# Attention and experts on one core: row maxima cut like the scores and issued a slot ahead, weighted values taken two units at a time

## The chip, the cores and the metric

One Trainium2 chip. The program runs on eight cores, each with one batch element of its own and the same weights; the cores exchange nothing. The metric is the device time in microseconds of the slowest core. Before the change it is 315.44 us (median of three runs, 315.2 to 318.0).

## The reference

```python
x = x + tanh(g_xattn[0]) * attention(layernorm(x), ctx_1024)   # x: (8, 256, 128), ctx: (8, 1601, 128)
x = x + tanh(g_ffn[0])   * experts(layernorm(x))
# attention: 16 heads of 64; q (scaled by 1/8), k, v with biases
scores = einsum('bqhf,bkhf->bhqk', q, k)
probs  = softmax(scores)
out    = einsum('bqhf,hfd->bqd', einsum('bhqk,bkhf->bqhf', probs, v), Wo) + bo
# experts: one shared and 7 routed, hidden size 352, silu(x@wg) * (x@wu) @ wd, top 2 of 7 by a sigmoid router
```

Everything is float32.

## The kernel before, in words

The sixteen heads are taken as eight **pairs** `j` (two heads of 64 fill the 128 partitions). The 1601 context positions are cut into seven **units** `u` for the scores: six of two 128-row tiles and a last one of 65 rows. One step of the main loop, a **slot** (j, u), is one unit of one pair.

Products that need more than the engine's reduced format are split in a high and a low part (`ctxT`, `kT`, `qT`, `xnT`, the weights): ScalarE (ACT) writes the high part out of PSUM, VectorE (DVE) writes the difference, and TensorE (PE) makes three passes, `PASSES`. All four compute engines run hand-written instruction streams that wait on semaphores; nothing reorders them.

What a slot (j, u) does before the change:

- **scores(j, u)** on PE: the transposed scores of both heads in two banks. A first matmul lays down minus the row maxima (`mrow`, L967), twelve more add k·q (L973). ACT takes the exponentials from there (L473) into `probs`, a ring of 4 units. POOL (GpSimd) adds the units up to the denominators `den` (L384 to L395), DVE in the last pair.
- **maxima(j+1, i)** on PE (L945): the scores of the *next* pair in plain layout, only for their row maxima. They are made in 8 chunks i (4 chunks of about 402 keys × 2 query tiles), each in two banks (one a head). DVE reduces each bank (`chunk_maximum`, L606), then `row_maximum` (L614). `MAX_IN` puts chunk 0 in slot 1, chunks 1 and 2 in slot 2, 3 and 4 in slot 3, 5 and 6 in slot 4, 7 in slot 5. **transpose_maxima(j+1)** (L952) in slot 6 turns the maxima on PE, and DVE copies them to `mrow` (`maximum_rows`, L618); scores(j+1, 0) wait for that at once.
- **weighted_values(j, u−1)** on PE (L991): probabilities of the unit before times values, into the one bank `PV`.
- **small jobs**: queries and the first two key chunks of pair j+1 in slot 0, the other key chunks in slots 1 and 2 (L880, copies L448/L453 on ACT and L593/L599 on DVE); in slot 2 the denominators (L1002) and the projection (L1011) of pair j−1; values of the next four heads (L880, copy L459) in slots 3 to 6; in pairs 2 to 5 one expert's weights are split in slot 3 and one in slot 5 (`expert_hi` on ACT L485/L486, `expert_lo` on DVE L653/L654).

PSUM is handed out in rings whose order `bank_order` fixes: five `R` banks for scores and maxima (two per job) and two `W` banks for the small jobs. A job waits until the job 5 (or 2) places before it in its ring has been read: `r_for`, `w_for`, `freed_by`. `maxima` and `scores` take both their banks before their first matmul.

Before the loop stands a **prologue**: loads, layer norm, transposes of the context in four groups (L906), the keys, maxima and values of pair 0. After the loop come the second layer norm and the experts.

Of the kernel before, what the change touches and what calls it, by code (L numbers as in the profile page):

```python
# [27 lines left out]
CHUNKS = [(0, 402, 402), (402, 402, 402), (804, 400, 400), (1204, SKE - 1204, SK - 1204)]  # L28
# [9 lines left out]
NMAX = NC * QT  # L38
# [12 lines left out]

MAX_IN = {1: (0,), 2: (1, 2), 3: (3, 4), 4: (5, 6), 5: (7,)}
EXPERT_IN = {(j, u): 2 * (j - 2) + (u == 5) for j in range(2, 6) for u in (3, 5)}


def value_group(j, u):

    if u < 3 or j // 2 + 1 >= H // QH:
        return None
    g = u - 3 if j % 2 == 0 else u + 1  # L60
    return (j // 2 + 1, g) if g < NV else None


def small_jobs(j, u):

    jobs = []
    if j + 1 < NP:
        if u == 0:
            jobs += [("q", j + 1), ("K", j + 1, 0), ("K", j + 1, 1)]
        if u in (1, 2):  # L70
            jobs.append(("K", j + 1, u + 1))
    if u == 2 and j:
        jobs += [("den", j - 1), ("o", j - 1)]
    if value_group(j, u):
# [12 lines left out]

def bank_order():

    jobs = list(FIRST)  # L90
    for j in range(NP):
        for u in range(NU):
            jobs.append(("S", j, u))
            if j + 1 < NP:
                jobs += [("M", j + 1, i) for i in MAX_IN.get(u, ())]
            jobs += small_jobs(j, u)
# [17 lines left out]
def build(nc, x, ctx, g_xattn, g_ffn, Wq, bq, Wk, bk, Wv, bv, Wo, bo,  # L114
# [48 lines left out]
    qT = sb("qT", [P, 2, 2, SQ], F32R, attn_only)  # L163
    cmax = sb("cmax", [P, 2, QT, 2, NC], F32, attn_only)
# [78 lines left out]
    def freed_by(key):  # L243
# [4 lines left out]
        if kind == "M":  # L248
            return max_done, 2 * (NMAX * key[1] + key[2]) + key[3] + 1
# [173 lines left out]
    def _(act):  # L423
# [69 lines left out]
        queries_hi(0)  # L493
        keys_hi(0, 0)
        for g in range(1, 4):
            context_hi(g)
            keys_hi(0, g)
        for g in range(NV):
            copy_values(0, g)

        for j in range(NP):
            for u in range(NU):
                exponentials(j, u)
                if u == 0 and j:
# [4 lines left out]
                if j + 1 < NP:  # L509
                    if u == 0:  # L510
                        queries_hi(j + 1)
                        keys_hi(j + 1, 0)
                        keys_hi(j + 1, 1)
                    if u in (1, 2):
                        keys_hi(j + 1, u + 1)
                if value_group(j, u):
                    copy_values(*value_group(j, u))
# [37 lines left out]
    def _(dve):  # L555
# [138 lines left out]
        for i in range(4, NMAX):
            chunk_maximum(0, i)
        row_maximum(0)
        maximum_rows(0)

        for j in range(NP):
            for u in range(NU):  # L700
                if j == NP - 1 and u >= 2:
                    add_last_probabilities(u - 1)
                if j + 1 < NP:
                    for i in MAX_IN.get(u, ()):
                        chunk_maximum(j + 1, i)
# [493 lines left out]
```

## Time and profile before

| | before |
|---|---|
| median of the runs | 315.44 us |
| the profiled execution: time, span | 314.54 us, 312.7 us |
| spans of the eight cores | 309.1 to 312.7 us |
| granted TensorE clock, mean of each core | 0.922 to 0.945 |
| busy share of the span: PE, DVE, ACT, POOL | 83%, 55%, 42%, 41% |
| first scores of pair 0 / pair 7 / first expert matmul | 35.0 / 256.3 / 281.2 us |

The span is that of the slowest core, from its first to its last instruction; the time has another 1.8 us around it. All rows below are of core 0. In a row of the timeline the first number is the start, the second the duration of the merged group, and the brackets say how long the engine sat idle before it and what released it. Matmuls overlap their predecessor's end, so the cost of a group is best read from its start to the start of the next.

### The profile page before, as it was taken

The page shows a single profiled execution, that of the slowest core. Times are in us where ns is not written, and L with a number is a line of the kernel's source. Part 1 is how long each engine was busy: PE and PEld are TensorE (multiplying, and loading weights), DVE is VectorE, ACT ScalarE, POOL GpSimd, SP SyncE. Part 2 cuts the span into 40 slices and gives each one's busy share as a digit, 9 for nine tenths or more (in the row PEclk, how much of TensorE's full clock was granted, in tenths as well). Part 3 has the DMA queues.
Part 4 walks back from the last instruction along what each step waited for, and adds up shares of the span by engine and source line. Part 5 has one row for each costly group of instructions (what it writes and reads, how often), then busy time and mean ns, then how long its engine had stood idle before and what let it go on. Part 6 is the DMA issues. An engine that isn't in the chain of part 4 may idle for free.

```text
span 312.7 us, 5376 instructions; the slowest of 8 cores (309.1 to 312.7 us)
## 1 busy us (share of the span) xinstructions
PE 258.1 (83%) x2003; PEld 190.3 (61%) x2003; DVE 171.0 (55%) x356; ACT 130.8 (42%) x258; POOL 126.9 (41%) x92
## 2 busy tenths in 40 slices
PE   5849898887988877987779877987689789989996
PEld 4626665665655655665446645665356557589995
DVE  2374356236526574356735584366725633746975
ACT  2312553463345244524434243524434224506673
POOL 5491065794673436054524436145516380000000
PEclk9956999999999999599968998799959999979999
DMA  5860000000050012100220022000000000000000
GB/s 141 222 98 2 0 3 0 1 2 1 2 138 2 0 48 59 33 2 0 71 70 2 1 63 66 12 2 0 0 2 0 2 0 3 0 2 1 2 2 17
DMA packets 11368, 8.39 MB, mean 27 GB/s; under 512 B 1534, under 2 KB 10960, under 8 KB 11344
## 3 DMA queue, kind: packets, MB, share of 16 engines
q1 hardware_dynamic: 11024, 7.92, 10.1%
q8 instruction: 17, 0.28, 0.4%
q10 hardware_dynamic: 320, 0.14, 0.2%
q14 instruction: 7, 0.06, 0.1%
HBM read 7.92 MB, written 0.13 MB: 26 GB/s over the span
## 4 chain that ended last, share of the span: by engine, by line
PE 64%; DVE 18%; ACT 8%; issue 4%; POOL 3%; DMA 1%; ACTq 0%; DVEq 0%
PE W L880 14%; PE PV L991 13%; PE R L973 11%; PE R L967 7%; PE R L1119 5%; PE R L945 4%; DVE cmax L606 4%; DVE w_spare L654 4%; PE W L1011 3%; POOL den L387 3%; DVE w_spare L653 3%; ACT probs L473 2%; PE PV L1022 2%; DVE kT L599 2%; ACT kT L453 2%
## 5 line engine op out<-in xcount | busy, mean ns | idle before, releaser
L387 POOL TENSOR_TENSOR den<-den,probs 128x1024 f32<-128x1024 f32 x28 | 66.4, 2370 | 64.2 <-ACT probs L473 64.0
L473 ACT ACTIVATE probs<-R 128x512 f32<-128x512 f32 (+1 forms) x112 | 57.2, 562 | 77.9 <-PE R L973 77.8
L606 DVE TENSOR_REDUCE cmax<-R 128x1 f32<-128x402 f32 (+2 forms) x128 | 66.7, 568 | 15.5 <-PE R L945 14.4
L991 PE MATMUL PV<-probs,vs 128*64 128x256 f32 (+1 forms) x416 | 58.9, 402 | 0.1
L973 PE MATMUL R<-qT,kT 64*128 64x256 f32 (+1 forms) x624 | 48.7, 288 | 0.0
L973 PEld LDWEIGHTS R<-qT,kT 64*128 64x128 f32 (+1 forms) x624 | 47.2, 193 | 2.0
L967 PE MATMUL R<-mrow,ones_r 64*128 64x512 f32 (+1 forms) x112 | 27.9, 492 | 18.6 <-DVE mrow L618 13.7
L384 POOL TENSOR_TENSOR den<-probs 128x1024 f32<-128x1024 f32 x7 | 16.7, 2382 | 56.0 <-ACT probs L473 56.0
L599 DVE SCALAR_TENSOR_TENSOR kT<-W,bcol,kT 128x402 fp32r<-128x402 f32 (+2 forms) x32 | 20.3, 634 | 34.7 <-ACT kT L453 34.6
L880 PE MATMUL W<-ctxT,wk_s 128*128 128x402 f32 (+2 forms) x96 | 31.0, 441 | 9.7 <-DVE ctxT L588 6.5
L945 PE MATMUL R<-kT,qT 64*128 64x402 f32 (+2 forms) x128 | 25.7, 397 | 14.5 <-DVE cmax L606 9.5
L991 PEld LDWEIGHTS PV<-probs,vs 128*64 128x64 f32 (+1 forms) x416 | 25.3, 138 | 17.6 <-issue 6.5
L453 ACT ACTIVATE kT<-W,bcol 128x402 fp32r<-128x402 f32 (+2 forms) x32 | 19.1, 597 | 36.8 <-PE W L880 36.8
L459 ACT ACTIVATE vs<-W 128x512 f32<-128x512 f32 (+1 forms) x28 | 15.9, 567 | 36.4 <-PE W L880 36.2
L880 PEld LDWEIGHTS W<-ctxT,wk_s 128*128 128x128 f32 x96 | 19.4, 234 | 19.1 <-issue 12.6
L967 PEld LDWEIGHTS R<-mrow,ones_r 64*128 64x128 f32 (+1 forms) x112 | 10.8, 184 | 31.6 <-issue 27.3
L880 PE MATMUL W<-wv_s,ctxT 128*128 128x256 f32 (+1 forms) x156 | 26.8, 309 | 0.5 <-ACT vs L459 0.5
L880 PEld LDWEIGHTS W<-wv_s,ctxT 128*128 128x128 f32 (+1 forms) x156 | 21.0, 195 | 10.0 <-issue 9.2
L945 PEld LDWEIGHTS R<-kT,qT 64*128 64x128 f32 x128 | 13.1, 193 | 21.3 <-issue 13.3
L593 DVE SCALAR_TENSOR_TENSOR qT<-W,bcol,qT 128x256 fp32r<-128x256 f32 x8 | 3.9, 484 | 28.4 <-ACT qT L448 28.4
L653 DVE TENSOR_TENSOR w_spare<-w_raw,w_spare 128x960 fp32r<-128x960 f32 x7 | 8.6, 1233 | 16.0 <-ACT w_spare L486 16.0
L1119 PE MATMUL R<-xnT,w_spare 128*128 128x256 f32 (+1 forms) x102 | 13.2, 279 | 0.0
(136 smaller groups left out, 293.0 us busy)
## 6 DMA issues: line engine op xcount, KB each, us to landing
w_raw<-in_L_ffn_routed_gate SPq DMA_DIRECT2D x7, 176.0 KB, 2.4
w_raw<-in_L_ffn_routed_up SPq DMA_DIRECT2D x7, 176.0 KB, 2.5
wo<-in_L_xattn_Wo SPq DMA_DIRECT2D x2, 512.0 KB, 9.8
w_raw<-in_L_ffn_routed_down SPq DMA_DIRECT2D x14, 64.0 KB, 2.3
ctx_raw<-in_ctx SPq DMA_DIRECT2D x3, 256.0 KB, 6.0
wq_raw<-in_L_xattn_Wq SPq DMA_DIRECT2D x1, 448.0 KB, 8.5
wk_raw<-in_L_xattn_Wk SPq DMA_DIRECT2D x1, 448.0 KB, 8.8
wv_raw<-in_L_xattn_Wv SPq DMA_DIRECT2D x1, 384.0 KB, 7.3
```

Source lines behind the costliest of these rows:

```text
L387: pool.tensor_tensor(den[:, j % 2], den[:, j % 2], probs[:, U % RING], ALU.add).then_inc(den_added, 1)
L453: act.activation(kT[:, j % 2, 0, at:at + n], w_bank(("K", j, c))[:, 0:n], ACT.Identity, bias=bcol[:, BK + j:BK + j + 1]).then_inc(k_hi, 1)
L473: act.activation(probs[0:n, U % RING, h, 0:m * SQ], r_bank(("S", j, u, h))[0:n, 0:m * SQ], ACT.Exp).then_inc(exp_done, 1)
L599: dve.scalar_tensor_tensor(kT[:, j % 2, 1, at:at + n], w_bank(("K", j, c))[:, 0:n], bcol[:, BK + j:BK + j + 1], kT[:, j % 2, 0, at:at + n] ...
L606: dve.tensor_reduce(cmax[:, j % 2, qt, h, c:c + 1], r_bank(("M", j, i, h))[:, 0:CHUNKS[c][2]], AX.X, ALU.max).then_inc(max_done, 1)
L653: dve.tensor_tensor(w[:, 1, full], w_raw[:, k, full], w[:, 0, full].bitcast(F32), ALU.subtract)
L880: last = pe.matmul(o, stationary(s), moving(m), start=start and i == 0, stop=stop and i == 2)
L945: pe.matmul(banks[h][:, 0:n], qT[rows, j % 2, 0, qt * P:(qt + 1) * P], kT[rows, j % 2, 0, at:at + n], start=True, stop=True).then_inc(row_ ...
L967: pe.matmul(banks[h][0:w, 0:m * SQ], ones_r[rows, 0:w], mrow[rows, j % 2, 0:m * SQ], start=True, stop=False, skip_group_check=True)
L973: last = pe.matmul(banks[h][0:w, i * SQ:(i + 1) * SQ], kT[rows, j % 2, s, at:at + w], qT[rows, j % 2, r, :], start=False, stop=(s, r) == P ...
L991: last = pe.matmul(PV[side * DH:(side + 1) * DH, h * SQ:(h + 1) * SQ], vs[0:w, q % 2, kt, a, :], probs[0:w, U % RING, h, i * SQ:(i + 1) * ...
L1119: last = pe.matmul(o[0:n, :], expert(e)[:, s, part * HID + at:part * HID + at + n], xnT[:, m, :], start=(i == 0), stop=(i == 2))
```

## The change

- Chunks of keys are 512, 512, 512 and 66 wide (before 402, 402, 400, 398).
- `maxima(j, u)` now goes by the scores' units: four matmuls of 256 keys (two query tiles × two heads), both query tiles of a head in one bank; the last unit 66 keys wide. DVE reduces a bank of 2×256 to two numbers (`unit_maximum`). So a pair has 7 maxima jobs and 14 reductions instead of 8 and 16.
- One maxima job stands in every slot, one slot ahead: (j+1, u+1) in slot (j, u), and (j+2, 0) in slot 6. Keys go to slots 0, 1, 3 (chunks 1, 2, 3 of pair j+1) and 5 (chunk 0 of pair j+2), queries of pair j+2 to slot 4; `qT` has three buffers. The scores wait for the low part of their own key chunk only.
- `maximum_rows` comes first in DVE's slot 6; `expert_hi` is in slots 2 and 5, `expert_lo` a slot later (3 and 6).
- weighted_values of units u−2 and u−1 stand together at the end of slots 2, 4 and 6; that of unit 6 at the end of the next slot 0. Values are in slots 1, 3, 4, 6 (even pairs) or 3, 4, 6 (odd ones), ahead of them. `transpose_maxima` stands ahead of the values in slot 6.
- Prologue: context group g+1 is transposed ahead of key chunk g, and all four groups ahead of the first maxima; queries(1), keys(1, 0) and maxima(1, 0) are made there.

```diff
-CHUNKS = [(0, 402, 402), (402, 402, 402), (804, 400, 400), (1204, SKE - 1204, SK - 1204)]
+CHUNKS = [(0, BANK), (BANK, BANK), (2 * BANK, BANK), (3 * BANK, SKE - 3 * BANK)]
...
+def keys_in(j, u):
+    at = {0: (j + 1, 1), 1: (j + 1, 2), 3: (j + 1, 3), 5: (j + 2, 0)}.get(u)
+    return at if at and at[0] < NP else None
+def maxima_in(j, u):
+    at = (j + 1, u + 1) if u + 1 < NU else (j + 2, 0)
+    return at if at[0] < NP else None
...
+        def unit_maximum(j, u):
+            w = SK - UNITS[u][0] * P if u == NU - 1 else 2 * P
             for h in range(2):
...
+                dve.tensor_reduce(cmax[:, j % 2, :, h, u], r_bank(("M", j, u, h)).rearrange("p (t k) -> p t k", t=QT)[:, :, 0:w], AX.X,
+                                  ALU.max).then_inc(max_done, 1)
...
                 if j == NP - 1 and u >= 2:
                     add_last_probabilities(u - 1)
...
+                if u == NU - 1 and j + 1 < NP:
+                    maximum_rows(j + 1)
+                if maxima_in(j, u):
+                    unit_maximum(*maxima_in(j, u))
...
+                if (j, u) in EXPERT_LO_IN:
+                    expert_lo(EXPERT_LO_IN[(j, u)])
...
         keep_warm(FILL[1])
         queries(0)
+        transpose_ctx(1)
         keep_warm(FILL[2])
         keys(0, 0)
-        transpose_ctx(1)
+        transpose_ctx(2)
         keys(0, 1)
+        transpose_ctx(3)
         maxima(0, 0)
         maxima(0, 1)
-        transpose_ctx(2)
         keys(0, 2)
...
                 scores(j, u)
-                if j + 1 < NP:
-                    for i in MAX_IN.get(u, ()):
-                        maxima(j + 1, i)
-                if u:
-                    weighted_values(j, u - 1)
-                elif j:
-                    weighted_values(j - 1, NU - 1)
...
+                if maxima_in(j, u):
+                    maxima(*maxima_in(j, u))
+                if keys_in(j, u):
+                    keys(*keys_in(j, u))
                 if u == 2 and j:
                     sum_probabilities(j - 1)
                     project(j - 1)
+                if u == 4 and j + 2 < NP:
+                    queries(j + 2)
+                if u == NU - 1 and j + 1 < NP:
+                    transpose_maxima(j + 1)
                 if value_group(j, u):
                     values(*value_group(j, u))
...
+                if u and u % 2 == 0:
+                    weighted_values(j, u - 2)
+                    weighted_values(j, u - 1)
+                if u == 0 and j:
+                    weighted_values(j - 1, NU - 1)
```

**PE, the end of a pair.** PE's instructions in slot 6 of pair 5 and the first of pair 6, before the change (L967 and L973 are the scores, L991 the weighted values, L880 values, L952 the transposed maxima):

```order
L967 MATMUL R<-mrow,ones_r 65x256 x2
L973 MATMUL R<-qT,kT 65x256 x6
L991 MATMUL PV<-probs,vs 64x256 x4
L952 MATMUL W<-ident,nmax 128x128 x2
L967 MATMUL R<-mrow,ones_r 128x512 x2
```

And after it, from the same scores to the next pair's (L987 and L993 are the scores, L963 maxima, L972 the transposed maxima, L897 values, L1011 weighted values):

```order
L987 MATMUL R<-mrow,ones_r 65x256 x2
L993 MATMUL R<-qT,kT 65x256 x6
L963 MATMUL R<-kT,qT 128x256 x4
L972 MATMUL W<-ident,nmax 128x128 x2
L897 MATMUL W<-wv_s,ctxT 65x256 x3
L1011 MATMUL PV<-probs,vs 64x256 x8
L987 MATMUL R<-mrow,ones_r 128x512 x2
```

Between the transpose and the scores that need its result stood nothing; now values and eight matmuls of weighted values stand there.

**PE, the middle of a pair.** Slot 3 of pair 2 before the change, up to the next slot's scores:

```order
L967 MATMUL R<-mrow,ones_r 128x512 x2
L973 MATMUL R<-qT,kT 128x256 x12
L945 MATMUL R<-kT,qT 128x402 x2
L945 MATMUL R<-kT,qT 128x400 x2
L991 MATMUL PV<-probs,vs 64x256 x4
L880 MATMUL W<-wv_s,ctxT 128x256 x6
```

After it, slots 3 and 4 of the same pair:

```order
L987 MATMUL R<-mrow,ones_r 128x512 x2
L993 MATMUL R<-qT,kT 128x256 x12
L963 MATMUL R<-kT,qT 128x256 x4
L897 MATMUL W<-ctxT,wk_s 128x66 x3
L897 MATMUL W<-wv_s,ctxT 128x256 x6
L987 MATMUL R<-mrow,ones_r 128x512 x2
L993 MATMUL R<-qT,kT 128x256 x12
L963 MATMUL R<-kT,qT 128x256 x4
L897 MATMUL W<-xnT,wq_s 128x256 x3
L897 MATMUL W<-wv_s,ctxT 128x256 x6
L1011 MATMUL PV<-probs,vs 64x256 x8
```

Two maxima jobs (four banks) stood in one slot; now there is one (two banks) in each.

**DVE, slot 3 to the end of pair 2.** Before (L606 reduces maxima, L653 and L654 are `expert_lo`, L614 and L618 make `nmax` and `mrow`):

```order
L653 TENSOR_TENSOR w_first<-w_raw,w_first 128x960
L654 TENSOR_TENSOR w_first<-w_raw,w_first 96x128
L606 TENSOR_REDUCE cmax<-R 128x1 x6
L614 TENSOR_REDUCE nmax<-cmax 128x2 x2
L653 TENSOR_TENSOR w_spare<-w_raw,w_spare 128x960
L654 TENSOR_TENSOR w_spare<-w_raw,w_spare 96x128
L618 CAST mrow<-W 128x512
```

After (L622 reduces maxima, L670 and L671 are `expert_lo`, L635 makes `mrow`, L609 and L615 the low parts of queries and keys):

```order
L670 TENSOR_TENSOR w_first<-w_raw,w_first 128x960
L671 TENSOR_TENSOR w_first<-w_raw,w_first 96x128
L622 TENSOR_REDUCE cmax<-R 128x2 x2
L609 SCALAR_TENSOR_TENSOR qT<-W,bcol,qT 128x256
L622 TENSOR_REDUCE cmax<-R 128x2 x2
L631 TENSOR_REDUCE nmax<-cmax 128x2 x2
L615 SCALAR_TENSOR_TENSOR kT<-W,bcol,kT 128x512
L635 CAST mrow<-W 128x512
L622 TENSOR_REDUCE cmax<-R 128x2 x2
L670 TENSOR_TENSOR w_spare<-w_raw,w_spare 128x960
L671 TENSOR_TENSOR w_spare<-w_raw,w_spare 96x128
```

The pair's second expert stood ahead of `mrow` and now stands behind it, and behind the reductions of the maxima that were issued a slot ahead.

## Rows read from the trace of the kernel before

**Rows 1.** The page: busy time of TensorE, and its granted clock in 40 slices.
```profile
PE 258.1 (83%) x2003; PEld 190.3 (61%) x2003; DVE 171.0 (55%) x356; ACT 130.8 (42%) x258; POOL 126.9 (41%) x92
PEclk9956999999999999599968998799959999979999
```

**Rows 2.** Windows, pairs 0 to 6: length, busy PE PEld DVE ACT POOL, PEclk, DMA, GB/s.
```profile
123.80:158.40 34.60, 27.38 (x208) 18.84 (x209) 19.75 (x34) 14.13 (x27) 15.06 (x8) 0.90 0.12 32
...
227.90:256.30 28.40, 24.86 (x195) 16.94 (x195) 13.81 (x30) 10.61 (x20) 12.67 (x7) 0.89 0.00 1
sum 221.30, PE 181.62 PEld 126.03 DVE 119.15 ACT 92.95 POOL 108.11; mean PE 25.95 PEld 18.00 DVE 17.02 ACT 13.28 POOL 15.44
```

**Rows 3.** Waits: waiting engine and line, releaser, us in total, times, longest.
```profile
PE R L967 <- DVE mrow L618: 13.7, 7, 3.1
...
PE R L945 <- DVE cmax L606: 9.5, 15, 0.6
...
PE R L945 <- issue: 5.1, 6, 1.0
PE R L967 <- DVE cmax L606: 5.0, 4, 1.2
...
PE W L1011 <- DVE kT L599: 3.4, 6, 0.6
...
PE W L880 <- DVE qT L593: 2.9, 3, 1.0
```

**Rows 4.** Timeline of DVE, slots 3 to 5 of pair 2: start, us.
```profile
112.35 2.45 DVE L654 TENSOR_TENSOR w_first<-w_raw,w_first 96x128 fp32r<-96x128 f32 x1
114.72 3.15 DVE L606 TENSOR_REDUCE cmax<-R 128x1 f32<-128x400 f32 x6
...
121.58 1.35 DVE L654 TENSOR_TENSOR w_spare<-w_raw,w_spare 96x128 fp32r<-96x128 f32 x1
122.86 0.68 DVE L618 CAST mrow<-W 128x512 fp32r<-128x512 f32 x1
```

**Rows 5.** Timeline of POOL beside it.
```profile
112.28 2.36 POOL L387 TENSOR_TENSOR den<-den,probs 128x1024 f32<-128x1024 f32 x1 [2.30 <-ACT probs L473]
```

**Rows 6.** Timeline of PE: the wait after pair 2, then slot 1 of pair 3.
```profile
123.78 0.50 PE L967 MATMUL R<-mrow,ones_r 64*128 64x512 f32 x2 [2.26 <-DVE mrow L618]
...
129.36 0.80 PE L967 MATMUL R<-mrow,ones_r 64*128 64x512 f32 x2
...
131.23 0.54 PE L945 MATMUL R<-kT,qT 64*128 64x402 f32 x2
```

**Rows 7.** Timeline of PE: slot 1 of pair 1.
```profile
66.36 0.51 PE L967 MATMUL R<-mrow,ones_r 64*128 64x512 f32 x2
...
67.41 0.35 PE L945 MATMUL R<-kT,qT 64*128 64x402 f32 x2
67.68 1.08 PE L991 MATMUL PV<-probs,vs 128*64 128x256 f32 x8
68.70 0.81 PE L880 MATMUL W<-ctxT,wk_s 128*128 128x400 f32 x3
69.43 0.50 PE L967 MATMUL R<-mrow,ones_r 64*128 64x512 f32 x2
```

**Rows 8.** Timeline of PE: values, and the last weighted values of all.
```profile
79.51 0.97 PE L880 MATMUL W<-wv_s,ctxT 128*128 128x256 f32 x6
...
271.46 1.54 PE L991 MATMUL PV<-probs,vs 128*64 128x256 f32 x12
```

**Rows 9.** Timeline of ACT: exponentials of one unit, a key chunk's copy.
```profile
67.68 1.09 ACT L473 ACTIVATE probs<-R 128x512 f32<-128x512 f32 x2 [0.62 <-PE R L973]
69.54 0.60 ACT L453 ACTIVATE kT<-W,bcol 128x400 fp32r<-128x400 f32 x1 [0.77 <-PE W L880]
```

**Rows 10.** Windows and timeline of PE: the prologue.
```profile
16.00:29.40 13.40, 8.40 (x28) 5.62 (x27) 8.05 (x17) 2.61 (x5) 8.38 (x5) 0.50 0.32 53
...
18.85 1.34 PE L880 MATMUL W<-ctxT,wk_s 128*128 128x400 f32 x3 [2.65 <-DVE ctxT L588]
```

More of the change, by code:

```diff
@@ L49 @@
 BQ, BK, BV = 0, NP, 2 * NP
-MAX_IN = {1: (0,), 2: (1, 2), 3: (3, 4), 4: (5, 6), 5: (7,)}
-EXPERT_IN = {(j, u): 2 * (j - 2) + (u == 5) for j in range(2, 6) for u in (3, 5)}
+EXPERT_IN = {(j, u): 2 * (j - 2) + (u == 5) for j in range(2, 6) for u in (2, 5)}
+EXPERT_LO_IN = {(j, u + 1): e for (j, u), e in EXPERT_IN.items()}
+VALUES_IN = ((1, 3, 4, 6), (3, 4, 6))
 def value_group(j, u):
-    if u < 3 or j // 2 + 1 >= H // QH:
-        return None
-    g = u - 3 if j % 2 == 0 else u + 1
-    return (j // 2 + 1, g) if g < NV else None
+    slots = VALUES_IN[j % 2]
+    if u not in slots or j // 2 + 1 >= H // QH:
+        return None
+    return (j // 2 + 1, slots.index(u) + (len(VALUES_IN[0]) if j % 2 else 0))
@@ L248, in freed_by @@
         if kind == "M":
-            return max_done, 2 * (NMAX * key[1] + key[2]) + key[3] + 1
+            return max_done, 2 * (NU * key[1] + key[2]) + key[3] + 1
         if kind == "ctx":
@@ L493, in _ @@
         queries_hi(0)
+        context_hi(1)
         keys_hi(0, 0)
[L495 to L498, printed above, removed]
+        context_hi(2)
+        keys_hi(0, 1)
+        context_hi(3)
+        keys_hi(0, 2)
+        keys_hi(0, 3)
+        for g in range(3):
+            copy_values(0, g)
+        queries_hi(1)
+        copy_values(0, 3)
+        keys_hi(1, 0)
+        for g in range(4, NV):
             copy_values(0, g)
@@ L916, in keys @@
             bank = w_for(("K", j, c))
[L917 removed]
+            at, n = CHUNKS[c]
             pe.wait_ge(wk_split, min(j, 1) + 1)
@@ L972, in scores @@
                         rows = half_rows(h)
-                        last = pe.matmul(banks[h][0:w, i * SQ:(i + 1) * SQ], kT[rows, j % 2, s, at:at + w], qT[rows, j % 2, r, :],
+                        last = pe.matmul(banks[h][0:w, i * SQ:(i + 1) * SQ], kT[rows, j % 2, s, at:at + w], qT[rows, j % 3, r, :],
                                          start=False, stop=(s, r) == PASSES[-1], skip_group_check=True)
@@ L1055, in _ @@
         values(0, 2)
-        maxima(0, 7)
+        queries(1)
         values(0, 3)
+        keys(1, 0)
         values(0, 4)
+        transpose_maxima(0)
         values(0, 5)
-        transpose_maxima(0)
+        maxima(1, 0)
         values(0, 6)
```

143 lines of the change are left out of this document (61 added, 82 removed).

## Prediction

> **What bounds the kernel now.** The page comes first: TensorE (PE) is busy 258.1 of 312.7 us and every other engine is under 60%, so PE's own order and its gaps make the time; and its granted clock is not steady: besides the prologue it falls in four or five places [rows 1]. Next the windows, cut at each pair's first scores. Pairs 0 to 6 take 221.3 us, in which PE is busy 181.6, so it sits idle 39.7 us [rows 2]. The waits say for what: the six entries with PE in front are 13.7 for `mrow`, 9.5 + 5.1 + 5.0 for banks whose maxima DVE has not reduced (the "issue" ones lie at the same second maxima job of a slot, so I count them here), 3.4 for a key's low part ahead of the projection and 2.9 for a query's: 39.6 us [rows 3]. The whole idle time is thus DVE being late for PE, while DVE is busy only 119.15 of 221.3 us [rows 2]. It is late by order, not by load.
>
> The second cost is the clock. Pairs 3 to 6 have a mean granted clock of 0.90, 0.90, 0.90 and 0.89 (first and last in [rows 2]), pairs 0 to 2 have 1.0. That is 0.2 × 34.6 + 0.2 × 35.0 + 0.2 × 34.5 + 0.22 × 28.4 = 27 us at 1.2 GHz, in four pieces, each after PE had idled 2.26 to 3.1 us for `mrow` [rows 3, 6]. A unit of scores takes 131.23 − 129.36 = 1.87 us there, 67.41 − 66.36 = 1.05 at 2.4 GHz [rows 6, 7], a factor of 1.78. So 27 us at half clock do the work of 15.2: they cost 11.9. PE's work in the seven pairs is 181.6 − 11.9 = 169.7 us at full clock.
>
> **The change, part by part.**
>
> *The wait for `mrow`, 13.7 us.* Before, the transposed maxima and the scores stand back to back. After, values (about 0.9, or 0.5 for the last group) and eight weighted-value matmuls stand between. A group of x8 costs 68.70 − 67.68 = 1.02 [rows 7], so two units are 2.04 and the cover is 2.5 to 2.9 us. Under it lie the transpose's latency and the copy of 0.68 [rows 4]. In pairs 2 to 5 the copy also stood behind `expert_lo`, whose small part alone takes 1.35 there; now it is ahead. All 13.7 us go, and with them what precedes each fall of the clock: another 11.9. Without the cover each pair would wait for the copy's 0.68 and two latencies again; without the move of `expert_lo`, up to 3.1.
>
> *The bank waits, 19.6 us.* Four banks of maxima and two of scores in one slot exceed the five there are, so PE waited for a reduction within the slot. Now a slot takes four. Scores then need the first exponential of the slot before and the maxima of two slots before; maxima need the first reduction of the slot before, a unit of scores and more earlier. Shortest slots: slot 1 of an odd pair, where maxima and keys cover about 1.1 us before the next scores; the exponentials need 0.55 for the first head [rows 9]. It fits.
>
> *Key and query waits, 6.3 us.* Keys now stand a slot ahead of the denominators and queries in slot 4, with whole slots before their banks are taken again. Gone.
>
> *New waits.* maxima(j+2, 0) in slot 6 read keys made in slot 5. From the end of slot 5's scores: last maxima 0.2, keys 0.85, scores of the 65-row unit 0.6, so PE wants the keys at 1.65. ACT has two exponentials first (1.09) and then the copy (0.60) [rows 9]: ready at about 1.95. A wait of 0.3. The values behind it take the bank of the same keys, whose low part is written by 2.75, against 2.65: 0.1 more. Say 0.45 a pair in pairs 0 to 5; pair 6, with few small jobs, waits some 0.8 for exponentials. Together 3.5 us. Behind the wait in slot 6 are queued the transposed maxima, covered by 2.5 us as above.
>
> *PE's work per pair.* Maxima cost 0.27 from start to start (67.68 − 67.41), and 0.35 to their own end, which is what counts where a wait follows [rows 7]: 2.7 for eight jobs. The new shape is not in the trace; at the pace of the scores' twelve (four 256-wide ones in a third of about 0.7) it is 0.24 and a start, 0.32; seven are 2.05: −0.65. Bounds: 0.24 to 0.45 each, −1.0 to +0.4. Keys: 402 wide ones take 0.73 a group (69.43 − 68.70) [rows 7], 512 wide ones at 2.4 GHz 0.14 more; the 66-wide group lies between 0.15 and 0.5: +0.2. Weighted values: x12 lasts 1.54 where x8 lasts 1.08 [rows 7, 8], so four more cost 0.46, not the 0.51 that half a group of 1.02 costs; joining two groups saves 0.1, three times a pair: −0.35. TensorEngine Tiling (Array Packing), Key Properties, in the Trainium skill says that changing the tiling mode drains the engine; the rows' 64*128, 128*64 and 128*128 are such modes, and the row agrees in sign. Sum: −0.8 a pair, −5.6 for seven.
>
> Moved to the prologue from pair 0: queries, 0.45, one key chunk, 0.85, one maxima job, 0.3: −1.6.
>
> The seven pairs: 169.7 − 5.6 − 1.6 + 3.5 = 166.0 us, after 221.3.
>
> *DVE as a check.* An expert pair has 19.75 us of DVE work [rows 2]. Sixteen reductions at 3.15/6 = 0.525 [rows 4] become twelve, by length, of about 0.65 and two of 0.25: 8.4 to 8.3. So DVE carries 19.5 in a pair of 24 to 25 us, 80%: it holds, with little slack. `expert_lo` in slot 3 still falls beside a POOL addition and then takes 2.45 us for its small part instead of 1.35 [rows 4, 5]. I walked pair 3 with these: `expert_lo` ends about 2.1 us after maxima of slot 4 are written, and those are not asked for until slot 5's maxima 4 us later. By GPSIMD Engine Reference, Specifications, in the Trainium skill, GpSimd shares its SBUF interfaces with VectorE when a vector instruction has two SBUF inputs; the trace agrees (it ends with POOL's operation, 114.64 against 114.80).
>
> *The prologue.* First scores at 35.0 before. From 16.0 to 29.4 PE runs at a granted 0.50, busy 8.4 of 13.4; of the 5.0 idle, 2.65 is one wait for a context's low part queued behind maxima on DVE, 2.35 its twin [rows 10]. With all context parts ahead of the first reductions these go. In return PE waits for DVE's reductions (1.3 a unit) between the first maxima: 0.6 + 1.0 + 1.3. Then the moved 1.6. If the half clock lasts some 7 us instead of 13.4, it gives back 6.4 × 0.44 = 2.8. So 35.0 − 5.0 + 2.9 + 1.6 − 2.8 = 31.7. Bounds: 29.3 (walked with the clock never falling) and 35.0.
>
> *The tail.* From pair 7's first scores 56.4 us before (312.7 − 256.3). The last unit's scores now precede sixteen plus four matmuls instead of twelve, so the last denominators' wait of about 1 us is hidden: 54.9, bounds 53.5 and 56.4.
>
> **Sum.** Span 31.7 + 166.0 + 54.9 = 252.6; with the 1.8 around it 254.4. The profiled execution (314.5) lies 0.9 below the median of 315.44: 255.
>
> **The rivals.**
>
> *DVE comes late again in pairs 2 to 5.* For it: 80% load, in-order waits, and the 2.45 us beside POOL. Two stalls of 1 us a pair with the clock falling again (3 us each, 11.9/4) give 255 + 4 × 5 = 275; a milder form without the clock 263. Against: each reduction is asked for a slot later than it is written.
>
> *It doesn't do what it says.* The idle time moves to waits for exponentials or to the ring of `probs`, now read two slots late. The ring holds four units, and unit u+4 needs u, taken by slot u+2. About 312 to 318.
>
> *Slower.* One mechanism: TensorE stays at 1.2 GHz through the loop. Then 162.5 us of work take 289, and the time is about 380. It decides from 60/0.78 = 77 us of the loop's work at half clock on. Against: from 281 us on PE is almost unbroken busy, and the clock digit stays 9 [rows 1]. TensorE: Matmul & The Clock Gate, Part 1, in the Trainium skill says that activity releases the throttle and idleness brings it back; by this rule the fuller loop stays at 2.4 GHz.
>
> **Chances.** The forecast, 249 to 261: 0.68. DVE late, 261 to 282: 0.25. No change: 0.04. Slower: 0.03. The predicted time is the first's, 255. The range, 249 to 270, takes in the bounds of the prologue and of the maxima and the milder half of the second case. About 1% is what a measurement of this kernel can tell from no change: faster by more 0.93, within 0.04, slower 0.03.
>
> **What would show it.** Right: pairs 0 to 6 in 160 to 172 us; no idle entry of PE for `mrow`; at most 5 us for `cmax`; granted clock 1.0 in pairs 1 to 6; first scores at 30 to 33 us; maxima of one unit in 0.3 us on PE; DVE at 18 to 20 us in an expert pair. Wrong: PE idle over 2 us in pairs 2 to 5 with DVE as releaser, or a clock below 0.95 there (the second case); a unit's maxima above 0.5 us; first scores after 35.

## The result, and the profile after

| | before | after |
|---|---|---|
| median | 315.88 us (315.2 to 318.0, 4 runs) | 261.75 us (261.35 to 261.86, 4 runs) |
| ratio after/before, 95% interval | | 0.8275 (0.8233 to 0.8316) |
| profiled execution: span | 312.7 us | 259.9 us |
| first scores of pair 0 / pair 7 / first expert matmul | 35.0 / 256.3 / 281.2 | 31.9 / 204.0 / 228.3 |
| pairs 0 to 6 | 221.3 us | 172.2 us |

The time is 17% shorter than before. Forecast were 255 us, 6.75 us less than measured. The ratios here and below leave out runs in which the cores of one die show a lower clock and a longer time.

The page of the changed kernel (core 7, the slowest), where [rows 1] stood before:

```profile
PE 242.0 (93%) x2099; PEld 189.4 (73%) x2099; DVE 185.3 (71%) x340; ACT 129.4 (50%) x258; POOL 129.0 (50%) x92
PEclk9985999999999999999799989999999999799999
```

TensorE's share rose from 83 to 93%, and of the clock's falls two light ones are left in the loop (the 7 and the 8 in the middle). The windows, one for each of pairs 1, 3 and 4, answer to [rows 2] (length, busy PE, PEld, DVE, ACT, POOL, PEclk, DMA, GB/s):

```profile
54.10:78.00 23.90, 23.65 (x226) 17.71 (x224) 16.30 (x30) 11.77 (x23) 20.86 (x14) 1.00 0.11 25
...
104.20:130.80 26.60, 25.14 (x222) 18.34 (x220) 23.14 (x33) 13.94 (x27) 16.61 (x8) 0.94 0.15 41
130.80:158.40 27.60, 26.15 (x231) 19.80 (x229) 22.63 (x33) 14.75 (x28) 15.07 (x7) 0.94 0.15 41
```

Pair 1 has almost no gap. Pairs 3 and 4 have 1.45 us of gaps each in slots 5 and 6, VectorE carries 23 us in them instead of under 20, and a part of each runs at 1.2 GHz. The gaps are the same on the other cores, but the falls are not. Core 0 of the same execution falls in pairs 2 and 5 instead, which take 27.7 and 26.7 us there against 26.2 and 25.2 here. Core 3 has its 1.45 us of gaps in each of the four pairs and reads 1.00 in all; two of its windows:

```profile
104.00:131.00 27.00, 25.55 (x241) 18.75 (x241) 24.09 (x34) 14.83 (x29) 16.93 (x8) 1.00 0.16 41
131.00:158.00 27.00, 25.55 (x235) 19.09 (x237) 23.37 (x34) 15.47 (x31) 15.90 (x7) 1.00 0.16 44
```

TensorE's waits, where [rows 3] stood:

```profile
PE R L963 <- issue: 2.8, 5, 0.7
PE W L897 <- DVE qT L609: 2.1, 4, 0.5
...
PE W L1022 <- DVE den L691: 1.3, 1, 1.3
PE R L963 <- ACT kT L464: 1.3, 5, 0.3
PE R L963 <- DVE cmax L622: 1.2, 2, 0.7
PE W L972 <- DVE kT L615: 0.8, 2, 0.6
PE R L987 <- DVE cmax L622: 0.7, 1, 0.7
```

There is no entry for `mrow` any more, 13.7 us before. New are slot 5's waits in pairs 2 to 5. TensorE's timeline in slots 5 and 6 of pair 2, then the next pair's scores (start, us):

```profile
97.97 0.41 PE L963 MATMUL R<-kT,qT 64*128 64x66 f32 x4 [0.67 <-issue]
98.92 0.96 PE L897 MATMUL W<-ctxT,wk_s 128*128 128x512 f32 x3 [0.53 <-DVE qT L609]
...
100.74 0.50 PE L963 MATMUL R<-kT,qT 64*128 64x256 f32 x4 [0.26 <-ACT kT L464]
101.18 0.44 PE L972 MATMUL W<-ident,nmax 128*128 128x128 f32 x2
...
104.23 0.50 PE L987 MATMUL R<-mrow,ones_r 64*128 64x512 f32 x2
```

The last maxima wait 0.67 for a bank, the keys 0.53 for the query's low part, and the next pair's first maxima 0.26 for the keys, as worked out. VectorE in the same pair shows why:

```profile
91.87 3.02 DVE L670 TENSOR_TENSOR w_first<-w_raw,w_first 128x960 fp32r<-128x960 f32 x1
94.82 2.45 DVE L671 TENSOR_TENSOR w_first<-w_raw,w_first 96x128 fp32r<-96x128 f32 x1
97.20 1.27 DVE L622 TENSOR_REDUCE cmax<-R 128x2 f32<-128x512 f32 x2
98.39 0.47 DVE L609 SCALAR_TENSOR_TENSOR qT<-W,bcol,qT 128x256 fp32r<-128x256 f32 x1
```

And GpSimd beside it:

```profile
91.49 2.39 POOL L398 TENSOR_TENSOR den<-den,probs 128x1024 f32<-128x1024 f32 x1 [2.86 <-ACT probs L484]
94.09 3.04 POOL L398 TENSOR_TENSOR den<-den,probs 128x1024 f32<-128x1024 f32 x1 [0.21 <-ACT probs L484]
```

*Both* parts of `expert_lo` are held up by a GpSimd addition. The large one ends 1.0 us after the first addition does (94.89 against 93.88), about the 1.15 us that it takes when nothing is in its way (experiment 3). The small one ends at 97.27, just behind the second addition (97.13). Slot 4's maxima, written at 93.05, are therefore reduced only from 97.20 on.

### The profile page after: what moved, and what is told of

Same layout as the page of the kernel before. It is cut to its first block, busy times and chain, and to the rows that moved or that the text cites. A ratio compares the mean times of both kernels' runs of the same rounds, so it can differ in the third digit from the quotient of the medians.

```text
span 259.9 us, 5536 instructions; the slowest of 8 cores (256.1 to 259.9 us)
## 1 busy us (share of the span) xinstructions
PE 242.0 (93%) x2099; PEld 189.4 (73%) x2099; DVE 185.3 (71%) x340; ACT 129.4 (50%) x258; POOL 129.0 (50%) x92
## 4 chain that ended last, share of the span: by engine, by line
PE 75%; DVE 17%; ACT 4%; DMA 1%; issue 1%; POOL 0%; DVEq 0%; ACTq 0%
PE PV L1011 16%; PE W L897 15%; PE R L993 11%; PE R L987 7%; PE R L1138 5%; DVE cmax L622 5%; PE R L963 5%; PE W L1031 3%; DVE w_spare L670 3%; PE W L1022 3%; DVE w_spare L671 3%; ACT kT L464 2%; PE PV L1042 2%; PE PV L1170 2%; DVE kT L615 1%; PE W L972 1%
## 5 line engine op out<-in xcount | busy, mean ns | idle before, releaser
L622 DVE TENSOR_REDUCE cmax<-R 128x2 f32<-128x512 f32 (+1 forms) x112 | 65.4, 628 | 25.3 <-PE R L963 25.2
L1011 PE MATMUL PV<-probs,vs 128*64 128x256 f32 (+1 forms) x416 | 52.7, 392 | 0.0
L993 PE MATMUL R<-qT,kT 64*128 64x256 f32 (+1 forms) x624 | 45.7, 276 | 0.0
L993 PEld LDWEIGHTS R<-qT,kT 64*128 64x128 f32 (+1 forms) x624 | 43.7, 181 | 2.0
L1011 PEld LDWEIGHTS PV<-probs,vs 128*64 128x64 f32 (+1 forms) x416 | 27.5, 139 | 17.1 <-ACT probs L484 2.4
L963 PE MATMUL R<-kT,qT 64*128 64x256 f32 (+1 forms) x224 | 24.9, 300 | 5.6 <-issue 2.8
L897 PE MATMUL W<-ctxT,wk_s 128*128 128x512 f32 (+1 forms) x96 | 27.5, 396 | 2.2 <-DVE qT L609 2.1
L615 DVE SCALAR_TENSOR_TENSOR kT<-W,bcol,kT 128x512 fp32r<-128x512 f32 (+1 forms) x32 | 20.2, 633 | 12.8 <-ACT kT L464 12.7
L897 PE MATMUL W<-wv_s,ctxT 128*128 128x256 f32 (+1 forms) x156 | 28.1, 320 | 0.0
L987 PE MATMUL R<-mrow,ones_r 64*128 64x512 f32 (+1 forms) x112 | 26.3, 465 | 0.8 <-DVE cmax L622 0.7
L963 PEld LDWEIGHTS R<-kT,qT 64*128 64x128 f32 x224 | 18.5, 196 | 9.4 <-issue 7.1
L897 PEld LDWEIGHTS W<-wv_s,ctxT 128*128 128x128 f32 (+1 forms) x156 | 23.3, 212 | 1.9 <-ACT vs L470 0.8
L464 ACT ACTIVATE kT<-W,bcol 128x512 fp32r<-128x512 f32 (+1 forms) x32 | 19.1, 598 | 9.9 <-PE W L897 9.7
L987 PEld LDWEIGHTS R<-mrow,ones_r 64*128 64x128 f32 (+1 forms) x112 | 10.1, 175 | 17.7 <-issue 10.7
L897 PEld LDWEIGHTS W<-ctxT,wk_s 128*128 128x128 f32 x96 | 15.2, 192 | 7.2 <-DVE qT L609 2.6
L670 DVE TENSOR_TENSOR w_spare<-w_raw,w_spare 128x960 fp32r<-128x960 f32 x7 | 15.2, 2176 | 0.0
L644 DVE TENSOR_SCALAR rden<-drec,tg 128x4 f32<-128x4 f32 x8 | 13.5, 1686 | 0.3
```

The source lines that it names most:

```text
L464: act.activation(kT[:, j % 2, 0, at:at + n], w_bank(("K", j, c))[:, 0:n], ACT.Identity, bias=bcol[:, BK + j:BK + j + 1]).then_inc(k_hi, 1)
L615: dve.scalar_tensor_tensor(kT[:, j % 2, 1, at:at + n], w_bank(("K", j, c))[:, 0:n], bcol[:, BK + j:BK + j + 1], kT[:, j % 2, 0, at:at + n] ...
L622: dve.tensor_reduce(cmax[:, j % 2, :, h, u], r_bank(("M", j, u, h)).rearrange("p (t k) -> p t k", t=QT)[:, :, 0:w], AX.X, ALU.max).then_in ...
L670: dve.tensor_tensor(w[:, 1, full], w_raw[:, k, full], w[:, 0, full].bitcast(F32), ALU.subtract)
L897: last = pe.matmul(o, stationary(s), moving(m), start=start and i == 0, stop=stop and i == 2)
L963: last = pe.matmul(banks[h][:, t * SQ:t * SQ + n], qT[rows, j % 3, 0, t * P:(t + 1) * P], kT[rows, j % 2, 0, at:at + n], start=True, stop= ...
```

## The experiments

The runs were made on three chips: the result above on the first, experiments 1 to 4 on a second, 5 to 8 on a third. The time of the kernel before was 315.88, 317.43 and 318.02 us on them. All ratios are to the kernel before on the same chip, and kernels that ran on different chips are compared by their ratios.

### 1. `mrow` first, in the kernel before

```diff
-                if (j, u) in EXPERT_IN:
+                if (j, u) in EXPERT_IN and u != 5:
                     expert_lo(EXPERT_IN[(j, u)])
                 if u == NU - 1 and j + 1 < NP:
                     maximum_rows(j + 1)
+                    if (j, 5) in EXPERT_IN:
+                        expert_lo(EXPERT_IN[(j, 5)])
```

> The kernel before, with one edit: in pairs 2 to 5 VectorE copies the maxima to `mrow` first in slot 6 and splits the second expert's weights behind it. Nothing else of the change. Theory (late `mrow` costs its own wait and then the clock): the four waits of 2.3 to 3.1 us for `mrow` shrink to about 1.0 as in pairs 1 and 6, which gives 6.8 us, and the granted clock stays at 1.0 in pairs 3 to 6, which gives another 11.9: a span of about 294 and a time of about 297. Rival (the clock falls for another reason, for instance at a steady rhythm of the loop): only the 6.8 us go, the windows of pairs 3 to 6 still show 0.90, time about 309.

Measured 303.63 us, ratio 0.9556 (0.9518 to 0.9594). Three windows over pairs 3 to 5 on its slowest core:

```profile
120.00:152.00 32.00, 26.06 (x222) 18.35 (x223) 19.66 (x36) 14.66 (x29) 15.56 (x8) 1.00 0.13 36
152.00:185.00 33.00, 27.07 (x232) 18.84 (x231) 20.13 (x34) 15.92 (x32) 17.08 (x8) 1.00 0.13 35
185.00:217.00 32.00, 25.11 (x214) 17.30 (x212) 20.49 (x36) 14.51 (x29) 16.02 (x8) 1.00 0.07 17
```

The place of one step on VectorE, with no work removed, keeps the clock at 1.0 where it was 0.90. The wait rows:

```profile
PE R L969 <- DVE mrow L618: 6.9, 7, 1.0
PE W L882 <- DVE qT L593: 6.5, 7, 1.0
```

Pair 6, behind these windows, reads 1.00 too, and so do pairs 2 to 6 on the other seven cores. The wait for `mrow` fell from 13.7 to 6.9, as expected. Pairs 2 to 6 took 165.4 us before (the five spans from 90.8 to 256.3) and take 150.8 here: −14.7, of which 6.8 are the wait and 7.9 the clock. The 11.9 us of half-clock cost were not all to be had: while TensorE ran at half pace, VectorE caught up, and the wait for the query's low part, 0.9 us a pair, did not show in pairs 3 to 6; here it stands in all seven pairs (6.5 against 2.9 in total). 7.9 + 3.6 = 11.5. The rest to the expected 297 us lies outside the loop: first scores at 36.9 instead of 35.0, and 58.5 us instead of 56.4 behind pair 7's first scores. The time itself lies halfway between theory (297) and rival (309); it is the granted clock, 1.00 throughout, that decides. So the clock theory holds, and the rival falls.

### 2. Weighted values one unit at a time

```diff
-                if u and u % 2 == 0:
-                    weighted_values(j, u - 2)
+                if u:
                     weighted_values(j, u - 1)
```

> The changed kernel, with weighted values of unit u-1 at the end of every slot u instead of two units at the end of every second slot. Theory (joining saves the gap between two groups on TensorE, 0.1 us each, three times a pair): 22 to 24 joins undone cost 2.4 us, time 264. Rival 1 (joining does more: its 2.04 us are the cover for `mrow` and one unit's 1.02 is too little): waits for `mrow` come back in pairs without values, and the time is 267 or more. Rival 2 (nothing): 262, because the shorter slots 1, 3 and 5 lost elsewhere what joining gained.

Measured 255.43 us, ratio 0.8039 (0.8000 to 0.8078): *faster* than the changed kernel, 0.8275 on the first chip and 0.8311 on another (experiment 5). None of the three expectations had that sign. (The changed kernel was not run on this chip; for the join that does the harm, experiment 6 compares on one chip.) Its windows for pairs 2 and 3, and the sum of all seven:

```profile
78.70:103.40 24.70, 24.66 (x231) 18.44 (x231) 18.52 (x32) 14.69 (x28) 15.08 (x11) 1.00 0.19 47
103.40:127.00 23.60, 23.60 (x224) 17.13 (x222) 19.62 (x33) 13.85 (x27) 15.05 (x8) 1.00 0.16 47
...
sum 162.50, PE 162.28 PEld 118.75 DVE 121.44 ACT 90.61 POOL 109.05; mean PE 23.18 PEld 16.96 DVE 17.35 ACT 12.94 POOL 15.58
```

TensorE has no gap left in seven pairs: 162.3 of 162.5 us. VectorE's share of pair 3 is 19.6 us, as forecast for the changed kernel, not 23.1. What joining changes there is its spacing: one unit's weighted values stand in slot 3 again, slot 4's exponentials come a microsecond later, and so does GpSimd's addition. VectorE and then GpSimd, pair 2:

```profile
92.94 2.84 DVE L670 TENSOR_TENSOR w_first<-w_raw,w_first 128x960 fp32r<-128x960 f32 x1
95.70 0.28 DVE L671 TENSOR_TENSOR w_first<-w_raw,w_first 96x128 fp32r<-96x128 f32 x1
```

```profile
92.39 2.37 POOL L398 TENSOR_TENSOR den<-den,probs 128x1024 f32<-128x1024 f32 x1 [2.00 <-ACT probs L484]
96.09 2.37 POOL L398 TENSOR_TENSOR den<-den,probs 128x1024 f32<-128x1024 f32 x1 [1.32 <-ACT probs L484]
```

The small part slips through between two additions, in 0.28 us. The large part still waits (2.84 us).

### 3. GpSimd's additions made small

```diff
+                n = 2 if 2 <= j <= 5 else 2 * SQ
-                pool.tensor_tensor(den[:, j % 2], den[:, j % 2], probs[:, U % RING], ALU.add).then_inc(den_added, 1)
+                pool.tensor_tensor(den[:, j % 2, :, 0:n], den[:, j % 2, :, 0:n], probs[:, U % RING, :, 0:n], ALU.add).then_inc(den_added, 1)
```

> The changed kernel, with GpSimd's additions of units 2 to 5 to the denominators in pairs 2 to 5 cut to 2 columns a head (that part of the denominators is left out). It takes away what VectorE's split of the experts' weights may collide with, and leaves VectorE's own instructions and all orders as they are. Theory (the two instructions of `expert_lo` in slot 3 each wait for a GpSimd addition, so VectorE is late for slot 5): their 3.0 and 2.45 us fall to about 1.2 and 0.3, PE's waits of 0.66 and 0.53 in slot 5 of pairs 2 to 5 go (4.8 us), the half clock in pairs 3 and 4 with them (2 to 3 us): time 254 to 256. Rival (VectorE is late because it carries too much, whatever GpSimd does): the waits in slot 5 stay and the time is within 1.5 us of the changed kernel, 260 to 262.

Measured 255.47 us, ratio 0.8049 (0.8011 to 0.8087). The slot-5 waits are gone, and the four pairs take 24.7, 23.7, 24.7 and 23.7 us instead of 26.3, 26.6, 27.6 and 25.2. VectorE's two instructions (min/median/max in ns of the seven large, then the seven small ones):

```profile
L671 DVE TENSOR_TENSOR w_spare<-w_raw,w_spare x7: 1149/1150/1152, 102.9 to 175.3; 128x960 fp32r<-128x960 f32 x7
L672 DVE TENSOR_TENSOR w_spare<-w_raw,w_spare x7: 280/1378/1386, 103.9 to 176.4; 96x128 fp32r<-96x128 f32 x7
```

The large part takes 1.15 us each time, where the changed kernel's median is 1.94 and its longest 3.03. The collision is the cause, not VectorE's load. (The kernel leaves out most of the denominators' sums, which changes no order. The small part's median of 1.38 remains; in slot 6 the 65-row addition and the fold were left whole.)

### 4. The small part of `expert_lo` a slot later

```diff
                 if (j, u) in EXPERT_LO_IN:
-                    expert_lo(EXPERT_LO_IN[(j, u)])
+                    expert_lo(EXPERT_LO_IN[(j, u)], 0 if u == 3 else 2)   # slot 3: the large part only
+                if (j, u - 1) in EXPERT_LO_IN and u == 4:
+                    expert_lo(EXPERT_LO_IN[(j, 3)], 1)                      # the small part
```

> The changed kernel, with the small part of `expert_lo` of slot 3 (96x128, L671) moved on VectorE from slot 3 to the end of slot 4, behind the maxima and the query's low part of that slot. Same work, and GpSimd as it was. Theory (one of the two collisions, 2.45 us, is what makes slot 4's maxima late): PE's waits of 0.66 and 0.53 in slot 5 of pairs 2 to 5 go, 4.8 us, and with them half clock in pairs 3 and 4, 2 to 3 us: time 254 to 257. Rival (the lateness only moves: the small part now delays the last maxima and so the transpose and the keys in slots 5 and 6): 260 to 263, with PE's waits now in slot 6.

Measured 255.62 us, ratio 0.8052 (0.8014 to 0.8090), with weighted values still joined and GpSimd's work whole. Pairs 2 to 5 take 24.7, 23.7, 24.7 and 23.7, the clock stays at 1.0 through the loop, and the rival's waits in slot 6 do not come: the order alone cures it. The collisions are not gone: on the timeline of VectorE the large part still takes 3.0 us and the small one, in its new place, 0.87. But nothing that TensorE waits for stands behind them in time. So joining can stay if the small part moves: 0.8052 here and 0.8039 with single units are the same within their intervals.

### 5. The changed kernel again, beside three variants

> The changed kernel itself, on the chip of the other three of this call. Two questions. Is its distance to the version with weighted values taken singly (ratios to the kernel before 0.8275 and 0.8039) a matter of chips? If so, 0.80 to 0.81 here; if not, 0.82 to 0.83, 261 to 263 us. And is the lower granted clock of the experts' stage that the four experiments show (0.81) the chip's or the kernels'? On the first chip the changed kernel had 1.0 there on most cores; if it is the chip's, some cores show about 0.81 here too.

Measured 264.52 us, ratio 0.8311 (0.8276 to 0.8346). Its pairs match those of the first chip within 0.03 us (26.3, 26.6, 27.6, 25.1 for pairs 2 to 5). So the distance to experiment 2 is no matter of chips. The second question is answered in part. In the experts' stage of one execution here, core 1 shows this window:

```profile
240.00:252.00 12.00, 12.00 (x92) 12.00 (x92) 8.91 (x26) 7.17 (x16) 0.00 (x0) 0.81 0.00 1
```

Cores 0, 2, 3, 6 and 7 read 0.81 in that window too, cores 4 and 5 read 1.00. On the first chip all eight cores of the same kernel read 1.00 there. So it is not the variants that bring it: the same kernel shows it in the profiled execution on one chip and not in that on another. From pair 7's first scores on, the slowest core takes 2.7 us longer here (58.6 against 55.9).

### 6. Joined in slots 2 and 6 only

```diff
-                if u and u % 2 == 0:
-                    weighted_values(j, u - 2)
-                    weighted_values(j, u - 1)
+                for v in {2: (0, 1), 3: (2,), 4: (3,), 6: (4, 5)}.get(u, ()):
+                    weighted_values(j, v)
```

> The changed kernel, with weighted values of units 2 and 3 taken singly (in slots 3 and 4) and only those of units 0, 1 and of 4, 5 joined, in slots 2 and 6. Theory (joining hurts through slot 3 alone: without weighted values there, two GpSimd additions follow each other closely, both parts of `expert_lo` wait for one, and slot 5 waits for VectorE): the 0.66 and 0.53 us in slot 5 of pairs 2 to 5 go as with single units, and two joins a pair are kept, 0.15 us each: ratio to before 0.80 to 0.805, 254 to 256 us. Rival (joining hurts through slot 5, which has no weighted values either and asks for the last maxima early): slot 5 still waits 1.2 us, 260 to 262.

Measured 256.73 us, ratio 0.8084 (0.8051 to 0.8117). Only slot 3 has its weighted values back, and slot 5 waits no more. Here the small part reads 0.28 us in pair 2 as in experiment 2:

```profile
92.51 3.00 DVE L670 TENSOR_TENSOR w_first<-w_raw,w_first 128x960 fp32r<-128x960 f32 x1
95.43 0.28 DVE L671 TENSOR_TENSOR w_first<-w_raw,w_first 96x128 fp32r<-96x128 f32 x1
```

So of the three joins only that of slots 3 and 4 does the harm: without it the ratio falls from 0.8311 to 0.8084, on one chip. The other two do not pay: the pairs take 24.1 (pair 1) and 23.8 (pairs 3 and 5), against 23.9 and 23.6 with single units. TensorE's slot 6 of pair 3 shows where it is lost. Here, and then with single units (experiment 2):

```profile
123.26 0.33 PE L987 MATMUL R<-mrow,ones_r 64*65 64x256 f32 x2
...
124.21 0.50 PE L963 MATMUL R<-kT,qT 64*128 64x256 f32 x4 [0.28 <-ACT kT L464]
...
125.40 1.95 PE L1011 MATMUL PV<-probs,vs 128*64 128x256 f32 x16
```

```profile
124.38 0.33 PE L987 MATMUL R<-mrow,ones_r 64*65 64x256 f32 x2
...
124.90 0.40 PE L963 MATMUL R<-kT,qT 64*128 64x256 f32 x4
...
125.95 1.08 PE L1011 MATMUL PV<-probs,vs 128*64 128x256 f32 x8
```

From the 65-row scores to the weighted values it takes 2.14 us with the join and 1.57 without, 0.57 more. The bracket names 0.28 of that as the wait for keys; single units in slot 5 cover it. Two joins save 0.3, so each pair ends some 0.2 us longer.

### 7. Maxima in their own slot

```diff
-    at = (j + 1, u + 1) if u + 1 < NU else (j + 2, 0)
-    return at if at[0] < NP else None
+    return (j + 1, u) if j + 1 < NP else None
...
-                if u == 5 and j + 1 < NP:
+                if u == NU - 1 and j + 1 < NP:
                     row_maximum(j + 1)
+                    maximum_rows(j + 1)
...
+                if value_group(j, u):
+                    values(*value_group(j, u))
                 if u == NU - 1 and j + 1 < NP:
                     transpose_maxima(j + 1)
-                if value_group(j, u):
-                    values(*value_group(j, u))
```

The edit does three things that go together: maxima are no longer a slot ahead, the transpose of slot 6 moves behind the values, and maxima(1, 0) leaves the prologue.

> The changed kernel, with maxima of pair j+1, unit u, in slot u instead of u-1 (they are no longer a slot ahead; in slot 6 TensorE does maxima, values, then the transpose, and VectorE reduces, joins and copies `mrow` in a row). All else is kept, also the shape of a maxima job. Theory (what pays is two banks a slot and the cover ahead of the next scores, which values and weighted values still give; the slot ahead adds little): waits of at most 0.5 us for `mrow`, and the wait of 0.27 us for the keys in slot 6 goes: within 2 us of the changed kernel in the same call. Rival (the slot ahead is what hides the chain): maxima of unit 6, reduction 0.5, row maxima 0.25, transpose, copy 0.7 do not fit under the joined weighted values (1.9 us), `mrow` waits of 1 us and more come back with falls of the clock: 270 or more.

Measured 267.19 us, ratio 0.8403 (0.8375 to 0.8431), beside 0.8311: 1.1% slower. The wait is a new one, and larger than expected:

```profile
PE W L969 <- DVE nmax L630: 6.6, 7, 1.5
```

The transpose on TensorE waits for VectorE's row maxima; the copy to `mrow` behind it is covered by the weighted values, as expected. Pair 1 takes 25.6 us instead of 23.9: the slot ahead, with the place of the transpose that goes with it, is worth 1.7 us where nothing else is late. Pair 3 takes 25.8 instead of 26.6 although its slot-5 waits stay: in this profile the clock reads 9 in every slice of the loop. So theory (within 2 us) and rival (270 or more) both missed, by 0.7 and 2.8 us: the chain does not fit, but in this profile it costs no fall of the clock.

### 8. The prologue's old order of context groups

The edit moves the transposes and both splits of groups 1, 2 and 3 back behind keys 0, maxima 1 and maxima 3.

> The changed kernel, with the prologue's old interleaving: context groups 2 and 3 are transposed and split behind maxima 0, 1 and 2, 3. Theory (the two waits of 2.65 and 2.35 us for a context's low part queued behind reductions come back, and the half clock lasts longer): first scores at 35 to 37 us instead of 32, the time 3 to 5 us above the changed kernel. Rival (VectorE's 14 reductions set the prologue anyway): within 1 us.

Measured 271.93 us, ratio 0.8557 (0.8520 to 0.8593), 7.4 us above the changed kernel. The pairs are the same to 0.05 us; first scores stand at 39.0 instead of 32.1. TensorE's timeline has the three waits for a context's low part:

```profile
13.71 1.32 PE L894 MATMUL W<-ctxT,wk_s 128*128 128x512 f32 x3 [1.82 <-DVE ctxT L601]
...
19.67 0.93 PE L894 MATMUL W<-ctxT,wk_s 128*128 128x512 f32 x3 [2.44 <-DVE ctxT L601]
...
24.89 0.82 PE L894 MATMUL W<-ctxT,wk_s 128*128 128x66 f32 x3 [3.09 <-DVE ctxT L601]
```

All 6.9 us are the prologue's. The rival falls, and the expected 3 to 5 us were too few: there are three such waits, not two, and the third is 3.09 us for a group of 65 rows.

## Why the prediction was right, and where it was off

**Right.** The waits for `mrow` are gone, and those for banks are down from 19.6 to 4.7 us (2.8 + 1.2 + 0.7), part of it in the prologue. The wait for keys in slot 6: 0.3 forecast, 0.26 measured. A unit's maxima on TensorE: 0.32 forecast, 0.32 to 0.34 from start to start. Experiment 1 shows by itself that the half clock stood behind the long waits: with waits of 2.3 to 3.1 us for `mrow` pairs 3 to 6 read 0.90, with waits of 1.0 us they read 1.00. It gives no limit below which the clock is safe, as the changed kernel's 1.45 us in three pieces show.

**Right by two errors that cancel: the prologue.** First scores: 31.7 forecast, 31.88 measured. But TensorE's waits between the first maxima were put at 0.6 + 1.0 + 1.3 = 2.9 us, and are 0.30 + 0.16 + 0.70 + 0.45 = 1.6:

```profile
14.03 0.51 PE L963 MATMUL R<-kT,qT 64*128 64x256 f32 x4 [0.30 <-DVE ctxT L604]
...
15.58 0.50 PE L963 MATMUL R<-kT,qT 64*128 64x256 f32 x4 [0.16 <-issue]
16.78 0.62 PE L963 MATMUL R<-kT,qT 64*128 64x256 f32 x4 [0.70 <-DVE cmax L622]
...
18.63 0.80 PE L963 MATMUL R<-kT,qT 64*128 64x256 f32 x4 [0.45 <-DVE cmax L622]
```

And the half clock, put at 7 us, lasts 10.2 (0.44 × 8 us × 2 + 0.20 × 8 us × 2, by the granted clock in these windows):

```profile
16.00:24.00 8.00, 6.84 (x34) 5.50 (x33) 7.10 (x14) 1.66 (x4) 7.44 (x5) 0.56 0.50 81
24.00:32.00 8.00, 7.36 (x41) 5.94 (x43) 3.09 (x8) 3.58 (x7) 0.00 (x0) 0.80 0.01 2
```

So it gives back 3.2 × 0.44 = 1.4 us and not 2.8. One term was 1.3 too high, the other 1.4 too generous: that the sum fits is luck. Experiment 8 measures the new order of context groups by itself: 6.9 us, where the prediction's terms make it 4.9 (5.0 + 2.8 − 2.9).

**Off: the seven pairs, 172.2 us instead of 166.0.** They lie just outside the 160 to 172 us given as a sign of being right, and both signs of the second case are there: TensorE idle for VectorE 4.8 us in pairs 2 to 5, and a clock of 0.94. The step that failed is the check of VectorE. It says that `expert_lo` in slot 3 "takes 2.45 us for its small part instead of 1.35" and that the maxima of slot 4 "are not asked for until slot 5's maxima 4 us later". The large part collided too (3.02 us), so `expert_lo` took 5.4 us, and it ended 4.2 us after slot 4's maxima were written (97.27 against 93.05), not 2.1: just when slot 5's maxima asked for the reduction. That gave 0.66 + 0.53 us in each of four pairs, 4.8 us. Behind such a gap the clock fell in two of them on this core, and on core 3 in none: 0.06 below 1.0 for 54.2 us is 6.5 us at 1.2 GHz, at 0.44 each 2.9 us. Together 7.7; the rest of the sum came out 1.5 too high, most of it in the new waits: 3.5 us forecast, 2.2 measured (1.3 for keys, 0.2 for their bank, 0.7 in pair 6). This is the second case of the prediction, "DVE comes late again in pairs 2 to 5", which had 0.25 and began at 261: the time lies at its mild end. For it the prediction named the load, the in-order waits and the 2.45 us beside GpSimd; what brought it on was this last, made worse by a part of the change I had booked as a pure gain.

**Off: joining weighted values, −0.35 us a pair.** The row agrees (x16 takes 1.88 us from start to start in the changed kernel, against 2 × 1.02), yet the join takes one unit's weighted values out of slot 3, and their cover in time was worth more than the gap: the change without this part has ratio 0.8039. Undoing it takes 2.9% off by the first chip's ratio and 3.3% by experiment 5's; undoing only the join of slots 3 and 4 takes off 2.7%, both sides on one chip (experiment 6). I costed it by TensorE's rows alone and did not ask whom it brings closer together on GpSimd.

**Off: the tail, 55.9 us instead of 54.9.** The denominators' wait was to be hidden. It is still 1.3 us, as the row `PE W L1022 <- DVE den L691` shows. In the last pair VectorE adds up the denominators unit by unit; that it falls behind there because the slots before are shorter is only my reading, and no run was made on it.

**The clock's worth** was counted once in the waits and once in full. The sum was not hurt, as both went, but experiment 1 shows the two are not independent: of the half clock's 11.5 us (7.9 + 3.6), 3.6 come back as waits if only `mrow` is cured.

**What stays open:** why some cores show a granted clock of 0.81 in the experts' stage (below), and why gaps of 1.45 us bring the half clock on in some pairs and cores and not in others. No run takes the new cut of the maxima alone (two banks a slot instead of four), so the fall of the bank waits from 19.6 to 4.7 us is read from the two traces and not shown by an experiment.

## What to carry to other kernels

When one engine is late by order and not by load, a wait it causes on TensorE can cost twice: its own length, and the half clock behind it; in experiment 1 moving two instructions on the late engine gave 4.4% with no work removed. Before grouping work on one engine, look at what the spacing between the groups does for the others: each join saved 0.15 us on TensorE, and one of the three cost 1.2 us a pair and the clock with it, because it pushed two GpSimd additions together, between which a VectorE instruction slips through when the units are taken singly. And of a change in several parts, run each undone: here one part went against the rest, and without it the ratio is 0.8039 instead of 0.8275 to 0.8311. The other parts were undone only in part: the place of `mrow` in the kernel before, the slot ahead, and the prologue's order.

## What the runs showed that I had not expected

- A VectorE instruction of four columns can last over 2 us. `rden` (`TENSOR_SCALAR`, 128x4) had taken 0.23 us each of eight times before; in the changed kernel:

```profile
L644 DVE TENSOR_SCALAR rden<-drec,tg x8: 230/2103/2380, 62.1 to 222.3; 128x4 f32<-128x4 f32 x8
```

  The one at 86.67 started beside GpSimd's addition of 86.27 to 88.63 and ended with it (88.65). With GpSimd's additions made small in pairs 2 to 5 (experiment 3) the median is back at 0.229, the longest still 2.381. It has one SBUF input and a scalar. GPSIMD Engine Reference, Specifications, in the Trainium skill names two such cases, two SBUF inputs or a 2-port mode; the trace agrees that a single-input instruction can be held up as well. TensorE never waited for it here.
- The collision runs both ways: a GpSimd addition, 2.37 us elsewhere, took 3.04 when it started (94.09) while VectorE's large part was still running (to 94.89).
- In the experts' stage, with TensorE busy without a gap, cores show a granted clock of 0.81 in every profile taken on the second and third chip. It is neither of the two levels 1.2 and 2.4 GHz, and no mixture of them shows: core 1 of experiment 5 reads 0.81 in every half microsecond from 235 to 250 us. In experiment 5 six cores read it, and cores 4 and 5 read 1.00; in experiment 2 all eight read it. On the first chip the changed kernel had 1.00 there on all eight. Whether the kernel before has it on the other two chips no profile shows, so its part in the ratios is open, and I have no run that says what sets it off.
